# Engine orders and PSUM slots of an attention and gated-FFN block laid out anew, on one Trainium2 core

### Which function is being tuned?

```
x = x + _layernorm(_L0_attn_ref(_layernorm(x, axis=-1), ...), axis=-1)
x = x + _layernorm(_L0_ffn_ref(_layernorm(x, axis=-1), ...), axis=-1)
# attention
c_kv = x @ W_dkv + b_dkv; v = c_kv @ W_uv + b_uv
q_rot = _apply_rotary((x @ W_dq + b_dq) @ W_qr + b_qr, cos, sin)
k_rot = _apply_rotary(x @ W_kr + b_kr, cos, sin)
out = softmax(q_rot @ k_rot^T / sqrt(32)) @ v @ W_o + b_o
# FFN
x = fwht(x * SU_ug) / SCALE
x_up   = x @ W_up.T   * (Wscale_ug[:INTER] * SCALE)
x_gate = x @ W_gate.T * (Wscale_ug[INTER:] * SCALE)
x = fwht(silu(x_gate) * x_up * SU_dp) / SCALE
x = x @ W_down.T * (Wscale_dp * SCALE)
```

### What does the change do?

The lists of steps of all five engines are written in another order, in the front and in the loop, and a few steps get another of the three PSUM banks. No step is added or taken away over the whole launch, and the functions behind the steps, their waits and their buffers are the same. The loop is cut at a later point of the batch: the front's list of TensorE now runs to `av.4.0` of batch 1 instead of `smax.2.4`. In the front, on VectorE, `mx.9` stands behind `dyl.2` instead of ahead of `dyl.0`, and `mx.10` behind `dyl.3` instead of `dyl.2`; SyncE's weight loads `lda.4` and `lda.2` stand ahead of `xl.2` and `xl.3`, and `ln1.0` stands ahead of `ldx.1`.

```diff
@@ -59,209 +59,212 @@
 ORDER = dict(
     PE="""
-        up.7@-1 smax.2.5 smax.2.6 gate.8@-1 smax.2.7 smax.2.8 smax.2.9 up.8@-1 st.22 gate.9@-1 st.23 smax.2.10
-        av.2.0 proj.3.0 st.24 av.2.1 down.6@-1 st.25 down.7@-1 smax.2.11 smax.2.12 down.8@-1 smax.2.13 smax.2.14
-        smax.2.15 up.9@-1 st.26 proj.3.1 st.27 gate.10@-1 up.10@-1 st.28 gate.11@-1 st.29 up.11@-1 gate.12@-1
-        st.30 st.31 up.12@-1 st.32 av.3.0 av.3.1 st.33 down.9@-1 st.34 gate.13@-1 up.13@-1 st.35 st.36
...
+        smax.3.1 smax.3.2 smax.3.3 down.12@-1 c.1@1 smax.3.4 smax.3.5 av.4.1 smax.3.6 gate.15@-1 st.40 up.15@-1
+        st.41 c.0@1 proj.0.0@1 down.13@-1 smax.3.7 down.14@-1 st.42 smax.3.8 smax.3.9 down.15@-1 smax.3.10
+        smax.3.11 gate.16@-1 smax.3.12 smax.3.13 st.43 up.16@-1 smax.3.14 smax.3.15 gate.17@-1 st.44 proj.0.1@1
+        up.17@-1 st.45 gate.18@-1 up.18@-1 st.46 gate.19@-1 st.47 av.5.0 st.48 st.49 st.50 up.19@-1 av.5.1
+        gate.20@-1 up.20@-1 proj.1.0@1 st.51 down.16@-1 down.17@-1 smax.0.0@1 smax.0.1@1 gate.21@-1 smax.0.2@1
...
     DVE="""
-        xs.0@1 low.6 low.7 ys.3@-1 gelu.4@-1 norm.1 low.8 low.9 yn.2@-1 gelu.5@-1 low.10 smax.2.0 smax.2.1
-        xs.1@1 gelu.6@-1 smax.2.2 smax.2.3 smax.2.4 smax.2.5 smax.2.6 xn.0@1 smax.2.7 gelu.7@-1 smax.2.8
-        smax.2.9 yn.3@-1 smax.2.10 gelu.8@-1 low.11 proj.3.0 low.12 xn.1@1 smax.2.11 smax.2.12 smax.2.13
-        smax.2.14 smax.2.15 mtok.2 low.13 gelu.9@-1 proj.3.1 gelu.10@-1 low.14 norm.2 xs.2@1 xn.2@1 low.15
...
+        gelu.3@-1 ys.2@-1 xs.0@1 xs.1@1 low.6 low.7 gelu.4@-1 yn.2@-1 low.8 norm.1 gelu.5@-1 xn.0@1 ys.3@-1
+        low.9 gelu.6@-1 low.10 smax.2.0 smax.2.1 gelu.7@-1 smax.2.2 smax.2.3 smax.2.4 smax.2.5 smax.2.6 smax.2.7
+        smax.2.8 yn.3@-1 smax.2.9 smax.2.10 gelu.8@-1 xn.1@1 low.11 proj.3.0 low.12 smax.2.11 smax.2.12
+        smax.2.13 smax.2.14 smax.2.15 mtok.2 xs.2@1 low.13 gelu.9@-1 norm.2 gelu.10@-1 xn.2@1 proj.3.1 xs.3@1
...
 MIDDLE = {('proj', 0, 0), ('proj', 1, 1), ('proj', 2, 0), ('proj', 3, 1), ('smax', 0, 11), ('smax', 0, 13),
-         ('smax', 0, 15), ('smax', 0, 2), ('smax', 0, 3), ('smax', 1, 1), ('smax', 1, 12), ('smax', 1, 3),
-         ('smax', 1, 5), ('smax', 1, 7), ('smax', 1, 9), ('smax', 2, 13), ('smax', 2, 3), ('smax', 2, 6),
-         ('smax', 2, 9), ('smax', 3, 10), ('smax', 3, 12), ('smax', 3, 15), ('smax', 3, 3), ('smax', 3, 5),
+         ('smax', 0, 2), ('smax', 0, 3), ('smax', 0, 7), ('smax', 1, 1), ('smax', 1, 12), ('smax', 1, 3),
+         ('smax', 1, 5), ('smax', 1, 7), ('smax', 1, 9), ('smax', 2, 10), ('smax', 2, 13), ('smax', 2, 3),
+         ('smax', 2, 6), ('smax', 3, 10), ('smax', 3, 12), ('smax', 3, 15), ('smax', 3, 3), ('smax', 3, 5),
          ('smax', 3, 8), ('st', 1), ('st', 11), ('st', 13), ('st', 15), ('st', 17), ('st', 19), ('st', 21),
-         ('st', 23), ('st', 25), ('st', 3), ('st', 31), ('st', 33), ('st', 36), ('st', 39), ('st', 4), ('st',
-         40), ('st', 45), ('st', 46), ('st', 50), ('st', 53), ('st', 56), ('st', 60), ('st', 7), ('st', 9),
-         ('v', 0), ('v', 3)}
+         ('st', 23), ('st', 25), ('st', 27), ('st', 3), ('st', 31), ('st', 33), ('st', 36), ('st', 39), ('st',
+         4), ('st', 40), ('st', 45), ('st', 46), ('st', 50), ('st', 53), ('st', 56), ('st', 60), ('st', 7),
...
 FRONT = dict(
     PE="""
-        aturn.0 aback.0 bos aturn.1 aback.1 c.1 warm.7 c.0 proj.0.0 proj.0.1 warm.7 warm.7 v.0 v.1 proj.1.0
-        warm.7 smax.0.0 smax.0.1 smax.0.2 warm.3 smax.0.3 smax.0.4 warm.3 smax.0.5 proj.1.1 smax.0.6 smax.0.7
-        warm.3 smax.0.8 smax.0.9 smax.0.10 smax.0.11 smax.0.12 warm.5 smax.0.13 smax.0.14 smax.0.15 warm.4
-        warm.10 dy.0 v.2 v.3 dy.1 st.0 st.1 dy.2 st.2 st.3 dy.3 st.4 st.5 smax.1.0 dy.4 smax.1.1 dz.0 smax.1.2
...
+        aturn.0 aback.0 bos aturn.1 c.1 aback.1 warm.7 c.0 proj.0.0 proj.0.1 warm.7 warm.7 v.0 v.1 proj.1.0
+        warm.7 smax.0.0 smax.0.1 smax.0.2 warm.3 smax.0.3 smax.0.4 smax.0.5 warm.3 proj.1.1 warm.3 smax.0.6
+        smax.0.7 smax.0.8 warm.5 smax.0.9 smax.0.10 smax.0.11 warm.4 smax.0.12 smax.0.13 smax.0.14 smax.0.15
+        warm.10 dy.0 v.2 v.3 dy.1 st.0 st.1 dy.2 st.2 st.3 dy.3 st.4 st.5 dy.4 dz.0 smax.1.0 smax.1.1 dz.1
...
     DVE="""
-        init xs.0 xs.1 xn.0 xs.2 xs.3 xn.1 xn.2 xn.3 amx.4 amx.3 amx.1 abias amx.2 amx.0 mx.0 adiag.0 asc amx.5
-        mx.1 adiag.1 xs.0@1 mx.2 asd c.1 mx.3 hads arow mx.4 c.0 dmx proj.0.0 mx.5 brow proj.0.1 mx.6 dsc xn.0@1
-        mx.7 v.0 proj.1.0 xs.1@1 v.1 smax.0.0 smax.0.1 smax.0.2 mx.8 smax.0.3 smax.0.4 smax.0.5 smax.0.6
-        smax.0.7 proj.1.1 smax.0.8 smax.0.9 smax.0.10 smax.0.11 smax.0.12 smax.0.13 smax.0.14 smax.0.15 mtok.0
-        mx.9 dyl.0 v.2 v.3 dyl.1 low.0 dyl.2 mx.10 low.1 dyl.3 low.2 smax.1.0 dyl.4 smax.1.1 smax.1.2 dzl.0
...
+        init xs.0 xs.1 xn.0 xs.2 xs.3 xn.1 amx.4 xn.2 amx.3 amx.1 xn.3 abias amx.2 amx.0 mx.0 adiag.0 asc amx.5
+        mx.1 adiag.1 mx.2 asd c.1 mx.3 hads arow mx.4 dmx c.0 proj.0.0 mx.5 brow proj.0.1 mx.6 dsc xs.0@1
+        proj.1.0 xn.0@1 mx.7 v.0 v.1 smax.0.0 smax.0.1 smax.0.2 mx.8 smax.0.3 smax.0.4 smax.0.5 proj.1.1
+        smax.0.6 smax.0.7 smax.0.8 smax.0.9 smax.0.10 smax.0.11 smax.0.12 smax.0.13 smax.0.14 smax.0.15 mtok.0
+        dyl.0 v.2 v.3 xs.1@1 dyl.1 low.0 dyl.2 mx.9 dyl.3 mx.10 low.1 low.2 smax.1.0 smax.1.1 dyl.4 smax.1.2
...
     SP="""
-        xl.0 xl.1 xl.2 xl.3 lda.4 lda.2 ldv.2 lda.3 lda.1 lda.5 ldx.0 ldv.0 lda.0 ldx.1 ln1.0 xl.0@1 ln1.1 ldx.2
-        ln1.2 ln1.3 ldv.3 ldx.3 ldv.4 ldx.4 xl.1@1 rl.0 ldv.1 ldx.5 raw.0 wput.0 ldx.6 wget.0 raw.1 ldx.7 raw.2
-        stk.0.0 stk.0.1 ldx.8 raw.3 ldx.9 ldx.10 stq.0 stk.1.0 stk.1.1 ldx.11 wput.1 dst.0 dst.1 wget.1 raw.4
...
+        xl.0 xl.1 lda.4 lda.2 ldv.2 xl.2 xl.3 lda.3 lda.1 lda.5 ldx.0 ldv.0 lda.0 ln1.0 ldx.1 xl.0@1 ln1.1 ln1.2
+        ldx.2 rl.0 ln1.3 ldv.3 ldx.3 ldv.4 ldx.4 ldv.1 ldx.5 rl.1 raw.0 wput.0 ldx.6 wget.0 raw.1 ldx.7 stk.0.0
+        stk.0.1 xl.1@1 raw.2 ldx.8 raw.3 ldx.9 ldx.10 stq.0 stk.1.0 xl.2@1 stk.1.1 ldx.11 dst.0 dst.1 wput.1
...
```

More of the change, by code:

```diff
@@ L67 @@
[L67 to L71, removed]
@@ new lines @@
+        up.17@-1 st.45 gate.18@-1 up.18@-1 st.46 gate.19@-1 st.47 av.5.0 st.48 st.49 st.50 up.19@-1 av.5.1
+        gate.20@-1 up.20@-1 proj.1.0@1 st.51 down.16@-1 down.17@-1 smax.0.0@1 smax.0.1@1 gate.21@-1 smax.0.2@1
+        st.52 up.21@-1 down.18@-1 smax.0.3@1 smax.0.4@1 down.19@-1 smax.0.5@1 st.53 gate.22@-1 st.54 st.55 st.56
+        up.22@-1 av.6.0 st.57 av.6.1 smax.0.6@1 gate.23@-1 smax.0.7@1 smax.0.8@1 smax.0.9@1 down.20@-1
+        smax.0.10@1 smax.0.11@1 down.21@-1 st.58 up.23@-1 st.59 st.60 gate.24@-1 st.61 st.62 down.22@-1 up.24@-1
@@ new lines @@
+        gate.25@-1 smax.0.12@1 proj.1.1@1 up.25@-1 st.63 av.7.0 smax.0.13@1 smax.0.14@1 smax.0.15@1 gate.26@-1
+        av.7.1 up.26@-1 v.0@1 down.23@-1 v.1@1 v.2@1 v.3@1 gate.27@-1 down.24@-1 st.0@1 st.1@1 up.27@-1
+        gate.28@-1 o.0 st.2@1 down.25@-1 up.28@-1 smax.1.0@1 st.3@1 gate.29@-1 o.1 st.4@1 st.5@1 down.26@-1
+        up.29@-1 smax.1.1@1 smax.1.2@1 down.27@-1 st.6@1 smax.1.3@1 o.2 gate.30@-1 st.7@1 av.0.0@1 smax.1.4@1
+        smax.1.5@1 up.30@-1 gate.31@-1 proj.2.0@1 up.31@-1 smax.1.6@1 av.0.1@1 smax.1.7@1 smax.1.8@1 down.28@-1
@@ new lines @@
+        o.3 smax.1.9@1 smax.1.10@1 down.29@-1 down.30@-1 st.8@1 st.9@1 down.31@-1 gate.0 up.0 gate.1 up.1
+        proj.2.1@1 smax.1.11@1 smax.1.12@1 gate.2 st.10@1 st.11@1 up.2 down.0 smax.1.13@1 smax.1.14@1 gate.3
+        smax.1.15@1 up.3 gate.4 st.12@1 st.13@1 up.4 st.14@1 down.1 gate.5 st.15@1 av.1.0@1 st.16@1 down.2
+        st.17@1 av.1.1@1 up.5 st.18@1 st.19@1 st.20@1 down.3 gate.6 up.6 gate.7 up.7 smax.2.0@1 st.21@1
+        smax.2.1@1 down.4 smax.2.2@1 smax.2.3@1 down.5 smax.2.4@1 smax.2.5@1 smax.2.6@1 gate.8 smax.2.7@1
@@ L85 @@
+        smax.2.8@1 up.8 smax.2.9@1 smax.2.10@1 gate.9 st.22@1 st.23@1 proj.3.0@1 av.2.0@1 av.2.1@1 st.24@1 up.9
+        st.25@1 down.6 smax.2.11@1 smax.2.12@1 smax.2.13@1 down.7 smax.2.14@1 smax.2.15@1 gate.10 st.26@1
+        st.27@1 st.28@1 up.10 down.8 st.29@1 gate.11 up.11 proj.3.1@1 st.30@1 gate.12 up.12 st.31@1 down.9
+        av.3.0@1 st.32@1 down.10 st.33@1 st.34@1 av.3.1@1 gate.13 st.35@1 st.36@1 up.13 gate.14 st.37@1 st.38@1
+        down.11 up.14 smax.3.0@1 st.39@1 av.4.0@1
     """,
@@ L102 @@
[L102 to L105, removed]
+        exp.21 exq.10 hid.6@-1 hid.7@-1 tanh.8@-1 yn.3@-1 xn.0@1 norm.1 exp.22 exr.11 exp.23 exq.11 exp.24
+        exr.12 exp.25 exq.12 hid.8@-1 xn.1@1 tk.3.0 tanh.9@-1 exp.26 exr.13 exp.27 exq.13 exp.28 tanh.10@-1
@@ new lines @@
+        exr.14 exp.29 exq.14 hid.9@-1 xn.2@1 norm.2 exp.30 hid.10@-1 exr.15 exp.31 exq.15 yl.0@-1 tanh.11@-1
+        tanh.12@-1 tk.3.1 exp.32 exr.16 exp.33 exq.16 exp.34 hid.11@-1 hid.12@-1 exr.17 exp.35 xn.3@1 exq.17
+        exp.36 exr.18 exp.37 exq.18 exp.38 tanh.13@-1 exr.19 exp.39 exq.19 norm.3 yl.1@-1 tanh.14@-1 hid.13@-1
+        c.1@1 hid.14@-1 exp.40 exr.20 tanh.15@-1 exp.41 c.0@1 exq.20 hid.15@-1 exp.42 exr.21 norm.4 exp.43
```

(99 more changed lines are left out.)

167 lines of the change are left out of this document (53 added, 114 removed), and 1 row of the table MIDDLE.

### Where does the old version spend its time?

How to read it: one execution, slowest core, us unless ns; L and a number is a source line. 1 busy time by engine, 2 the same in 40 slices (tenths; PEclk the granted TensorE clock), 3 DMA queues, 4 the chain that set the end, 5 groups by cost and what they waited for, 6 DMA issues and landing times.

```text
span 1940.8 us, 46270 instructions
## 1 busy us (share of the span) xinstructions
PE 1842.3 (95%) x18248; PEld 1286.9 (66%) x18248; DVE 1276.8 (66%) x2669; ACT 1159.5 (60%) x2003; POOL 940.2 (48%) x990
## 2 busy tenths in 40 slices
...
GB/s 250 246 115 139 130 77 55 121 126 72 88 120 134 73 73 137 108 123 77 109 126 131 72 91 101 141 76 80 127 124 121 72 93 113 117 70 75 136 76 76
DMA packets 351959, 213.15 MB, mean 110 GB/s; under 512 B 284160, under 2 KB 285440, under 8 KB 350720
## 3 DMA queue, kind: packets, MB, share of 16 engines
...
## 4 chain that ended last, share of the span: by engine, by line
PE 76%; DVE 8%; ACT 5%; issue 4%; POOL 3%; DMA 2%; SPq 1%; POOLq 0%; ACTq 0%; DVEq 0%
PE ps L913 29%; PE ps L938 15%; PE ps L849 5%; PE ps L839 4%; PE ps L860 4%; PE ps L905 4%; PE ps L871 4%; PE ps L750 3%; DVE mx L1403 2%; PE ps L808 2%; PE ps L874 2%; ACT p_hi L1089 2%; POOL p_lo L1516 1%; PE ps L738 1%; PE ps L818 1%
## 5 line engine op out<-in xcount | busy, mean ns | idle before, releaser
L1089 ACT ACTIVATE p_hi<-ps,exp_scale 128x512 f16<-128x512 f32 x512 | 352.1, 688 | 232.1 <-PE ps L860 228.5
L1516 POOL TENSOR_TENSOR p_lo<-p,p_hi 128x512 f16<-128x512 f32 x256 | 296.5, 1158 | 259.5 <-ACT p L1095 246.0
L1403 DVE TENSOR_REDUCE mx<-ps 128x1 f32<-128x512 f32 x512 | 331.5, 684 | 120.3 <-PE ps L849 118.0
L913 PE MATMUL ps<-x2T,gate_w 128*128 128x256 f16 x3072 | 377.5, 273 | 8.5 <-DVE room L1451 8.4
L913 PE MATMUL ps<-x2T,up_w 128*128 128x256 f16 x3072 | 377.4, 273 | 0.0
L938 PE MATMUL ps<-room 128*128 128x512 f16 x1536 | 363.4, 379 | 0.1
L1544 POOL TENSOR_TENSOR room<-room 128x256 f16<-128x256 f32 x256 | 171.9, 672 | 380.5 <-ACT room L1125 379.1
L913 PEld LDWEIGHTS ps<-x2T,gate_w 128*128 128x128 f16 x3072 | 297.6, 98 | 67.1 <-DVE room L1451 14.8
L913 PEld LDWEIGHTS ps<-x2T,up_w 128*128 128x128 f16 x3072 | 299.1, 98 | 48.0 <-issue 3.0
L1418 DVE TENSOR_TENSOR p_lo<-ps,p_hi 128x512 f16<-128x512 f32 x256 | 175.8, 687 | 171.2 <-ACT ps L1100 99.6
L938 PEld LDWEIGHTS ps<-room 128*128 128x128 f16 x1536 | 148.2, 97 | 163.8 <-issue 3.0
...
## 6 DMA issues: line engine op xcount, KB each, us to landing
room<-down_mid SPq DMA_DIRECT2D x256, 256.0 KB, 3.0
...
```

The costliest lines, as they stand in the source:

```text
L913: mm = nc.tensor.matmul(ffn_ps[i % 2][:, half * HALF:(half + 1) * HALF], weights[:, chunks[j // 4], kt, pw, j % 4 * P:(j % 4 + 1) * P], x2 ...
L1089: nc.scalar.activation(hi_buf(b, U)[:, 2 * j:2 * j + 2, :].rearrange("p h q -> p (h q)"), work[k], ACT.Exp, scale=exp_scale[:, 0:1]).then_ ...
L1403: nc.vector.tensor_reduce(mx[:, t, h:h + 1], work[k], AX.X, ALU.max).then_inc(sm_freed.sem, 1)
L1516: nc.gpsimd.tensor_tensor(lo, p32[:], hi, ALU.subtract).then_inc(p_low.sem, 1)
```

### What were the times without the change?

| | |
|---|---|
| time, median of 3 | 1946.56 us (1945.4 to 1946.8) |
| the profiled execution: its own time, its span | 1942.76 us, 1940.8 us |
| PE busy | 1842.3 us (95%) |
| DVE, ACT, POOL busy | 1276.8 (66%), 1159.5 (60%), 940.2 us (48%) |
| mean granted TensorE clock | 0.991 of full speed |

### What was expected?

TensorE was taken to set the time from the end of the front on. From 1946.6 us, 4 us in the loop and 2 us in the front were subtracted, giving 1940.6 us, likely between 1931 and 1951.

### Did it help?

Run time went down by 1.4%.

The changed kernel takes 1919.9 us (median of 4, 1916.3 to 1920.5) against 1946.5 us: 26.6 us or 1.4% less, ratio 0.9862 with a 95% interval of 0.985 to 0.9875. The profiled execution took 1920.5 us, its span 1918.6 us.

What follows compares the result with a forecast made beforehand.

Steps and rivals of the forecast that it cites:

- The limit: From the end of the front on, TensorE sets the time; the change can only win or lose its idle time.
- ceiling of 27 us for the loop: Loop: 3.9 us left in a batch beside TensorE's busy time, over some seven batches, at most 27 us to win.
- the share of that ceiling: Loop: a new order mends waits in part and makes others anew, a net 0.6 us a batch, 4 us in all.
- misfits: Loop: TensorE's waits of 1.8 us for gelu, 1.0 for rope, 0.6 for a score bank, as short misfits between lists.
- The front: Front: earlier transposition issue and two x tiles behind weight loads gain 2 us together; the moved maximum reductions gain nothing.
- input transposition: Front: the transposition for the first projection took 8.87 us; its issue moves ahead of a 1 MB load.
- The strongest way to the other side: Loop: a new 1.0 us misfit recurs seven times; with an x tile 2 us late, about 1956 us; slower: chance 0.2.

### Why was the prediction right in direction and far too small?

**The limit was named rightly.** The forecast was that TensorE sets the time through the loop, that all other engines have slack, and that the change can only win TensorE's idle time. TensorE's busy time stayed within 5 us of 1842 us, and its idle time in a batch fell from 3.4 to 0.5 us. The prediction worked out a ceiling of 27 us for the loop, 3.9 us in each of seven batches. The loop's list runs six times, and a batch of 212.7 us has 3.4 us of idle time, which makes 20.6 us.

**The step that failed is the share of that ceiling.** The prediction assumed that a new order mends the waits in part and makes as many anew elsewhere, a net 0.6 us a batch and 4 us in all; nothing in the profile said so. Measured were 3.62 us in each of the five full batches between the 32nd and the 192nd gelu step (212.73 to 209.11 us), 18.1 us, and about 22 us over the six passes and the tail, which is the whole difference of the two profiled executions. This is the main cause of the outcome: the new lists free TensorE of the waits for VectorE, 3.0 us in all, that came back once in each loop batch. The kernel falls from 1946.5 to 1919.9 us, forecast were 1940.6 with 1931 as the lower end. With the whole idle time in place of the share, the prediction's own sum would have come to 1946.6 - 20.6 - 2 = 1924 us.

**A wait costs a little more than its length.** Of the 3.62 us a batch, 2.95 are idle time and 0.66 busy time, with the same operations. Where nothing waits, a product of twelve matmuls is listed with 1.47 us and the next one starts after 1.31 us, so 0.16 us lie under its successor; at a wait, by the next two numbers, they do not. With one gelu step put ahead of two instructions in VectorE's list, the product behind it began 1.29 us after the one ahead of it where it had begun 2.42 us after: 1.13 us for a wait listed with 0.96.

**The waits are nearly independent and add up.** With one pair of neighbours swapped in VectorE's loop list of the kernel before (the gelu step ahead of the two tiny instructions that store the row maxima), it took 5.6 us less. With four such swaps, aimed at waits of 0.96, 1.00, 0.58 and 0.43 us a batch, it took 16.9 us less, where 6 x 2.97 = 17.8 us were expected, and the batch came down to 209.7 us, 3.0 of the 3.6 us that the changed kernel won. What turned up elsewhere was small: 0.2 us for a slow transfer in two of five batches with the one swap, and 0.2 us a batch for GpSimd with the four. Each of the four waits had one step ahead of it in VectorE's list that TensorE was not waiting for. TensorE does not recover a wait, as it has no other idle time to give; VectorE is busy for 148 of 213 us, and a step put later on it cost next to nothing. That asymmetry is what the prediction should have read from 209 of 213 us against 148 us. That it makes such an order easy to find is an argument; no run tests it.

**More than half of the waits stood behind a collision.** The two longest, 1.96 of 3.3 us a batch, stood behind VectorE instructions of 128x1 and 128x16 elements that took 1.1 and 2.2 us (two of them) where GpSimd was at work, and take 0.15 and 0.44 us otherwise. For the first it is shown: written as a TENSOR_SCALAR the 128x1 product takes 0.20 us beside GpSimd too, and with that alone, and no step moved, the wait of 1.00 us a batch for the rope multiplication went away and the kernel took 5.1 us less. For the second, of 0.96 us, it is an estimate: 1.8 us of the two instructions' 2.24 are hold-up, more than the wait, but no run took it away with the order as it was. The prediction saw these waits and called them misfits without looking at what stood in front of them. The same effect spoiled a forecast later on: with the gelu step put back behind the row maxima in the changed kernel, 15 us more were expected and 8.2 us measured. GpSimd had to wait for the late gelu step itself, so it was idle there and the row maxima took 0.44 instead of 1.84 us.

**The front.** Two microseconds were forecast, and the pair of traces shows none. The first gelu step starts at 353.6 us before and at 352.4 us in the changed kernel, 1.2 us earlier, but TensorE has 11 matmuls, about 1.4 us, more to do behind it. The first projection, whose input transposition the prediction wanted earlier, starts at 39.2 us in both traces with the new front and at 39.3 to 41.8 us in the four with the old one, so something may have been won there that a single pair does not show. This stretch varies by itself: in the four traces with the old front the first gelu step starts between 353.6 and 359.9 us, in the two with the new front at 352.4 and 355.1 us. The 26.6 us of the timed runs exceed the 22.2 us of the profiled executions because that of the kernel before was 3.8 us faster than its median and that of the changed kernel 0.6 us slower. What the new front is worth stays open, as does what the new choice of PSUM banks and the new lists of the other engines are worth; none was tried alone.

**The strongest way to the other side**, one new wait of 1 us in every batch, did not come about; one of 0.4 us did, for ScalarE. Its price was of the right kind: with the gelu step put back, a wait of 0.7 us came back and each batch took 0.9 us more. But it needed a step to be placed badly, and in the new lists none is to that extent.
